# Four projections taken row chunk by row chunk in front of a scan on VectorE

### Which function is being tuned?

```python
xm = xa[:, :, None] + sx[:, :, None] * (maa_stack + xxx)
xk, xw, xv, xr, xg = (xm[:, :, j] for j in range(5))
w = jnp.exp(-jnp.exp(time_decay + jnp.tanh(xw @ td_w1) @ td_w2)).reshape(b, l, h, s_)
r = (xr @ Wr.T).reshape(b, l, h, s_)
k = (xk @ Wk.T).reshape(b, l, h, s_)
v = (xv @ Wv.T).reshape(b, l, h, s_)
g = jax.nn.silu(xg @ Wg.T)
...
def step(s, rkvw):
    r_t, k_t, v_t, w_t = rkvw
    a = k_t[..., :, None] * v_t[..., None, :]
    out = jnp.einsum('bhi,bhij->bhj', r_t, u * a + s)
    s = a + w_t[..., :, None] * s
    return (s, out)
```

### What does the change do?

It projects one chunk of output rows at a time ("lines") in the order of LINES, four of them ahead of the scan and twelve, with the four sums of r*u*k, inside the stream of products that runs beside the scan. For that all five mixes are made first, in four buffers. The stream grows from 120 products to 160 (48 of projections, 4 sums, 108 of keys and values), its first ten stand ahead of the first read of states, and the rest is spread over the reads. v is stored chunk by chunk, three of the stores behind the repeats of pairs 3, 8 and 9. Eighteen loads of weights stand ahead and sixteen beside the repeats. The key tile of one head moves to the later tiles (PRE_SLOTS). GpSimd weighs keys and values in smaller steps between its copies.

```diff
--- before.py
+++ after.py
@@ -61,7 +61,7 @@
 
 
 NE = 20
-PRE_SLOTS = 18
+PRE_SLOTS = 17
...
 FIRST_EARLY = 2 * RING
-PACED = FIRST_EARLY + 2
-LOAD_BESIDE = {3 + 2 * i: PACED + i for i in range(12)}
+PACED = 18
+LOAD_BESIDE = {p: PACED + i for i, p in enumerate((2, 4, 6, 7, 9, 10, 12, 13, 15, 16, 18, 19, 21, 22, 24, 25))}
+STORED_BEHIND = {3: 1, 8: 2, 9: 3}
+
+
+LINES = [("v", 0), ("k", 0), ("v", 1), ("r", 0), ("k", 1), ("r", 1), ("s", 0), ("v", 2), ("v", 3), ("s", 1), ("k", 2), ("r", 2),
+         ("k", 3), ("r", 3), ("g", 0), ("g", 1), ("s", 2), ("s", 3), ("g", 2), ("g", 3)]
+LINE_AT = {line: n + 1 for n, line in enumerate(LINES)}
+LINES_AHEAD = 4
...
-    r_used = {W_V: (proj_mm, C), W_K: (proj_mm, 2 * C), W_R: (proj_mm, 3 * C), W_G: (proj_mm, 4 * C), W_O: (wo_mm, C),
+    line_mm, wo_mm, fk_mm, fr_mm, fv_mm = sem("line_mm"), sem("wo_mm"), sem("fk_mm"), sem("fr_mm"), sem("fv_mm")
+
+
+    r_used = {W_V: (line_mm, LINE_AT["v", 3]), W_K: (line_mm, LINE_AT["k", 3]), W_R: (line_mm, LINE_AT["r", 3]),
+              W_G: (line_mm, LINE_AT["g", 3]), W_O: (wo_mm, C),
...
+    m += [early_sb(f"m{i}", [P, C, N]) for i in (2, 3)]
...
+    states = [sx, s.below_og]
 
     flat_decay = decay[:, 0, :, :].rearrange("p b t -> p (b t)")
...
-    inputs = {W_V: m[1], W_K: m[0], W_R: m[1], W_G: m[0], W_O: og, W_FK: ffn_k, W_FR: ffn_r, W_FV: key_sq}
+    inputs = {W_V: m[1], W_K: m[2], W_R: m[3], W_G: m[0], W_O: og, W_FK: ffn_k, W_FR: ffn_r, W_FV: key_sq}
...
-    BA = [psum[:, c // 2, (c % 2) * N:(c % 2) * N + N] for c in range(C)]
+    TD_B = [psum[:, 2 + c // 2, (c % 2) * N:(c % 2) * N + N] for c in range(C)]
     BF = [bank[i] for i in (0, 1, 6, 7)]
-    MIX_B = [[psum[:, first + c // 2, (c % 2) * N:(c % 2) * N + N] for c in range(C)] for first in (0, 4, 0, 6, 0)]
-    GATE_B = [s.K_B, s.V_B]
+    MIX_B = [[psum[:, first + c // 2, (c % 2) * N:(c % 2) * N + N] for c in range(C)] for first in (0, 4, 0, 4, 0)]
+    LINE_B = [s.K_B, s.V_B] * (LINES_AHEAD // 2) + bank[0:2] * ((len(LINES) - LINES_AHEAD) // 2)
     k_out, v_out = s.k_out, s.v_out
...
-    PRODUCTS = C * (4 + 2 * len(RECUR_HEADS))
-    RECUR_PRODUCTS = [min(PRODUCTS, PRODUCTS * max(p - AHEAD, 0) // NP) for p in range(NP + READ_LAG + 1)]
+    STREAM = [(kind, c, kc) for kind, c in LINES[LINES_AHEAD:] for kc in (range(C) if kind != "s" else range(C - 1, C))]
+    LINE_PRODUCTS = len(STREAM)
+    STREAM += [("early v", 2, c) for c in range(C)]
+    STREAM += [("early " + kind, head, c) for head in RECUR_HEADS for kind in "kv" for c in range(C)]
+    FIRST = 10
+    RECUR_PRODUCTS = [min(2 * p, FIRST) if p <= READ_LAG + 2 else
+                      min(len(STREAM), FIRST + (len(STREAM) - FIRST) * (p - READ_LAG - 2) // (NP - READ_LAG))
+                      for p in range(NP + READ_LAG + 1)]
 
     def recur_outs(u):
 
-        ends = [(kind, head, C * n + C - 1) for n, (kind, head) in
-                enumerate([("g", 1), ("g", 2), ("g", 3), ("v", 2)] + [(kind, head) for head in RECUR_HEADS for kind in "kv"])]
         low, high = (RECUR_PRODUCTS[2 * v] for v in (max(u - 1, 0), u))
         if u == NU:
-            high = PRODUCTS
-        return [(kind, head) for kind, head, end in ends if low <= end < high]
+            high = len(STREAM)
+        return [(kind, at) for kind, at, c in STREAM[low:high] if c == C - 1]
...
+
+    def store_values(sp, c):
+
+        sp.wait_ge(line_out, LINE_AT["v", c])
+        sp.dma_start(v_home[c, :, :].rearrange("(n b) t -> b n t", b=JQ), v_t[:, c, :]).then_inc(v_stored[c], 16)
 
     def repeat_values(sp, p):
 
@@ -639,23 +656,31 @@
             sp.dma_start(dst, src).then_inc(mix_const_loaded, 16)
         for n in range(2, 6):
             s.load_early(sp, n)
-        for n in range(6, 12):
+        for n in range(6, PACED):
             s.load_early(sp, n)
         sp.dma_start(sel_r[:, :, :], ins.sel_r).then_inc(sel_loaded, 16)
         sp.dma_start(heads[:, :], ins.heads).then_inc(sel_loaded, 16)
-        for n in range(12, PACED):
-            s.load_early(sp, n)
-        for c in range(C):
-            sp.wait_ge(proj_out, C + c + 1)
-            sp.dma_start(v_home[c, :, :].rearrange("(n b) t -> b n t", b=JQ), v_t[:, c, :]).then_inc(v_stored[c], 16)
+        store_values(sp, 0)
+        sp.wait_ge(td_mm, C + 1)
         for p in range(NP):
             repeat_values(sp, p)
+            if p in STORED_BEHIND:
+                store_values(sp, STORED_BEHIND[p])
             if p in LOAD_BESIDE:
                 s.load_early(sp, LOAD_BESIDE[p])
         for n in range(UNITS_BEHIND):
             s.load_unit(sp, n)
         for n in range(PACED + len(LOAD_BESIDE), len(EARLY)):
             s.load_early(sp, n)
+
+    def weigh_keys(pool, c):
+        pool.wait_ge(uk_ready, c + 1)
+        pool.wait_ge(line_out, LINE_AT["r", c])
+        nc.gpsimd.tensor_tensor(ruk[c], ruk[c], seqs(r_t, c), ALU.mult).then_inc(ruk_ready, 1)
+
+    def weigh_values(pool, c):
+        pool.wait_ge(line_out, LINE_AT["s", c])
+        nc.gpsimd.tensor_tensor(og[:, c, :], og[:, c, :], v_t[:, c, :], ALU.mult).then_inc(diag_ready, 1)
 
     def gpsimd(pool):
         s.clear_words()
...
@@ -669,17 +694,34 @@
                 pool.wait_ge(scanned, (u - 1) * 2)
             nc.gpsimd.tensor_copy(inflow[u % 2][:, :, :, 0], state0[:, c, q * JQ:q * JQ + JQ, :]).then_inc(first_set, 1)
             if u == 1:
-                pool.wait_ge(mixed, len(MIXES))
-                for k in range(C):
-                    pool.wait_ge(proj_out, 3 * C + k + 1)
-                    pool.wait_ge(uk_ready, k + 1)
-                    nc.gpsimd.tensor_tensor(ruk[k], ruk[k], seqs(r_t, k), ALU.mult).then_inc(ruk_ready, 1)
-            if u == 2:
-                for k in range(C):
-                    pool.wait_ge(sums_out, k + 1)
-                    nc.gpsimd.tensor_tensor(og[:, k, :], og[:, k, :], v_t[:, k, :], ALU.mult).then_inc(diag_ready, 1)
+                weigh_keys(pool, 0)
+            elif u == 2:
+                weigh_keys(pool, 1)
+                weigh_values(pool, 0)
+            elif u == 3:
+                weigh_values(pool, 1)
+            elif u == 4:
+                weigh_keys(pool, 2)
+                weigh_keys(pool, 3)
+            elif u == 5:
+                weigh_values(pool, 2)
+                weigh_values(pool, 3)
 
     def scalar(act):
+        def line_done(act, kind, c):
+            at = LINE_AT[kind, c]
+            act.wait_ge(line_mm, at)
+            if kind == "g":
+                act.wait_ge(diag_ready, c + 1)
+                act.wait_ge(v_stored[c], 16)
+            to = {"v": v_t, "k": k_t, "r": r_t, "s": og, "g": gate}[kind]
+            nc.scalar.activation(to[:, c, :], LINE_B[at - 1], ACT.Silu if kind == "g" else ACT.Copy).then_inc(line_out, 1)
+
+        def key_bonus(act, c):
+            act.wait_ge(line_out, LINE_AT["k", c])
+            act.wait_ge(mixed, len(MIXES))
+            nc.scalar.activation(ruk[c], seqs(k_t, c), ACT.Copy, scale=col(V_U, c)).then_inc(uk_ready, 1)
+
         def read_out(c):
             act.wait_ge(read_mm, PC * (c + 1))
             nc.scalar.activation(og[:, c, :], READ_B[c % 2], ACT.Copy).then_inc(og_ready, 1)
...
         nc.scalar.activation(tw, BB[0][0:DD, :], ACT.Tanh).then_inc(td_tanh, 1)
         s.early_value_out(act, 1)
         act.wait_ge(zero_ready, 1)
-        nc.scalar.activation(decay[:, :, :, 0], zeros[:, :, :], ACT.Copy).then_inc(zeroed, 1)
-        for c in range(C):
-            act.wait_ge(td_mm, 2 + c)
-            nc.scalar.activation(gate[:, c, :], BB[c], ACT.Exp, bias=col(V_DECAY, c)).then_inc(td_exp, 1)
+        line_done(act, "v", 0)
+        nc.scalar.activation(decay[:, :, :, 0], zeros[:, :, :], ACT.Copy).then_inc(decayed, 1)
+        for c in range(C):
+            act.wait_ge(td_mm, 3 + c // 2 * 2)
+            nc.scalar.activation(k_t[:, c, :], TD_B[c], ACT.Exp, bias=col(V_DECAY, c)).then_inc(td_exp, 1)
             act.wait_ge(td_exp, c + 1)
-            nc.scalar.activation(decay[:, c, :, 1:L], seqs(gate, c)[:, :, 0:L - 1], ACT.Exp, scale=-1.0
-                                 ).then_inc(proj_out, 1)
+            nc.scalar.activation(decay[:, c, :, 1:L], seqs(k_t, c)[:, :, 0:L - 1], ACT.Exp, scale=-1.0
+                                 ).then_inc(decayed, 1)
 
         s.prepare_table(act, ACT.Silu)
-        act.wait_ge(proj_out, C)
-        for n in range(1, len(MIXES) - 1):
-            f = MIXES[n]
-            dst = {MIX_K: k_t, MIX_V: v_t, MIX_R: r_t}[f]
-            for c in range(C):
-                act.wait_ge(proj_mm, C * (n - 1) + c + 1)
-                nc.scalar.activation(dst[:, c, :], BB[c], ACT.Copy).then_inc(proj_out, 1)
-                if f == MIX_K and c == C - 1:
-                    act.wait_ge(mixed, len(MIXES))
-                    act.wait_ge(proj_out, 3 * C)
-                    for k in range(C):
-                        nc.scalar.activation(ruk[k], seqs(k_t, k), ACT.Copy, scale=col(V_U, k)).then_inc(uk_ready, 1)
```

(189 more changed lines are left out.)

1 line of the change is left out of this document (removed).

### What does the profiler show before the change?

How to read it: one execution, slowest core, us unless ns; L and a number is a source line. 1 busy time by engine, 2 the same in 40 slices (tenths; PEclk the granted TensorE clock), 3 DMA queues, 4 the chain that set the end, 5 groups by cost and what they waited for, 6 DMA issues and landing times.

```text
span 426.3 us, 7289 instructions; the slowest of 8 cores (423.4 to 426.3 us)
## 1 busy us (share of the span) xinstructions
PE 411.9 (97%) x2714; PEld 363.2 (85%) x2714; DVE 295.5 (69%) x582; ACT 216.4 (51%) x525; POOL 31.9 (7%) x31
## 2 busy tenths in 40 slices
PE   7999999999999999999999999998999999999996
PEld 5768887767666688889899999987899999999996
DVE  0673287999999558517578676866677877589642
ACT  1515232121223526414777767774777787589631
POOL 0000035333431000000000000000000000000000
PEclk9999988999999999889999999999999999999899
DMA  7999765677748231113144335442153344616301
GB/s 200 338 323 337 204 201 151 188 199 231 213 152 231 90 93 52 53 51 100 50 138 142 118 107 183 158 153 95 49 167 132 103 145 144 208 48 193 104 2 49
DMA packets 20657, 62.80 MB, mean 147 GB/s; under 512 B 2064, under 2 KB 3216, under 8 KB 20624
## 3 DMA queue, kind: packets, MB, share of 16 engines
q1 hardware_dynamic: 19984, 61.63, 46.1%
q10 hardware_dynamic: 640, 0.72, 0.7%
HBM read 61.29 MB, written 1.05 MB: 146 GB/s over the span
## 4 chain that ended last, share of the span: by engine, by line
PE 74%; DVE 15%; issue 4%; ACT 4%; DMA 1%; DVEq 0%
PE psum L1521 15%; PE psum L1470 14%; PE psum L971 12%; PE psum L1487 4%; PE psum L446 3%; PE psum L1506 3%; PE psum L458 3%; PE psum L415 3%; PE psum L431 3%; DVE r_inflow L828 2%; DVE r_sx L838 2%; DVE r_m L838 2%; PE psum L1041 2%; DVE w_lo L339 2%; PE psum L1496 1%
## 5 line engine op out<-in xcount | busy, mean ns | idle before, releaser
L339 DVE TENSOR_TENSOR w_lo<-raw,w_hi 128x1024 fp32r<-128x1024 f32 x60 | 72.6, 1221 | 6.5 <-ACT w_hi L333 3.1
L333 ACT ACTIVATE w_hi<-raw 128x1024 fp32r<-128x1024 f32 x60 | 62.2, 1054 | 0.0
L1470 PE MATMUL psum<-a_h_hi,w_hi 128*128 128x256 f32 (+1 forms) x192 | 57.9, 302 | 1.7 <-ACT a_h_hi L1308 1.4
L1521 PE MATMUL psum<-a_c_hi,w_hi 128*128 128x256 f32 x192 | 54.8, 286 | 0.9 <-DVE a_c_lo L343 0.7
L1470 PE MATMUL psum<-a_h_hi,w_lo 128*128 128x256 f32 (+1 forms) x192 | 54.4, 283 | 0.0
L1521 PE MATMUL psum<-a_c_hi,w_lo 128*128 128x256 f32 x192 | 54.1, 282 | 0.0
L1521 PE MATMUL psum<-a_c_lo,w_hi 128*128 128x256 f32 x192 | 54.1, 282 | 0.0
L1470 PE MATMUL psum<-a_h_lo,w_hi 128*128 128x256 f32 (+1 forms) x192 | 52.9, 283 | 0.0
L446 PE MATMUL psum<-r_ctx,whole 128*128 128x256 f32 x160 | 40.6, 386 | 0.9 <-ACT k L388 0.9
L458 PE MATMUL psum<-raw,r_ctx 128*128 128x256 f32 x160 | 40.5, 387 | 0.5 <-ACT r_gate L752 0.5
L1470 PEld LDWEIGHTS psum<-a_h_hi,w_hi 128*128 128x128 f32 x192 | 36.8, 192 | 3.5 <-ACT a_h_hi L1308 1.7
(11 more groups left out here) (182 smaller groups left out, 862.1 us busy)
## 6 DMA issues: line engine op xcount, KB each, us to landing
raw<-in_weights SPq DMA_DIRECT2D x78, 512.0 KB, 3.6
whole<-in_weights SPq DMA_DIRECT2D x18, 512.0 KB, 12.6
r_v_rep<-v_home SPq DMA_DIRECT2D x32, 256.0 KB
r_ctx<-in_ctx SPq DMA_DIRECT2D x1, 512.0 KB, 8.1
v_home<-r_gate SPq DMA_DIRECT2D x4, 128.0 KB
out<-x SPq DMA_DIRECT2D x2, 256.0 KB, 2.1
r_mix_td<-in_mix_td SPq DMA_DIRECT2D x1, 448.0 KB, 11.0
x<-in_x ACTq DMA_DIRECT2D x1, 256.0 KB, 6.2
```

What stands on the lines that cost most here:

```text
L333: nc.scalar.activation(w_high[slot][:, :], raw[slot][:, :], ACT.Copy).then_inc(w_hi, 1)
L339: nc.vector.tensor_tensor(w_low[slot][:, :], raw[slot][:, :], w_high[slot][:, :].bitcast(F32), ALU.subtract).then_inc(w_lo, 1)
L1470: mm = nc.tensor.matmul(dst, wp[a][:, off + c * P:off + c * P + P], src[b][:, c, 0:width], start=n == 0, stop=n == len(order) - 1)
L1521: mm = nc.tensor.matmul(out_bank(c), wp[a][:, PIECE + c * P:PIECE + c * P + P], src[b][:, :], start=first and c % 2 == 0 and i == 0, stop= ...
```

### What were the times without the change?

| | before |
|---|---|
| time, median of 3 runs | 428.18 us (427.77 to 429.53) |
| profiled execution, its time | 428.07 us |
| its span on the slowest core | 426.3 us (cores 423.4 to 426.3) |
| TensorE busy | 411.9 us, 97% |
| VectorE busy | 295.5 us, 69% |
| ScalarE busy | 216.4 us, 51% |
| mean granted clock, slowest core | 0.98 |
| DMA | 62.80 MB, mean 147 GB/s |

### What did the forecast say?

The prediction took TensorE and VectorE together to bound the recurrence, with TensorE the sole bound after the change. It summed 428.2 - 4.3 (idle or slow time) + 1.6 (new waits) = 425.5 us, range 420.5 to 430.5.

### Did it help?

Slower: a run takes 2.3% more time than it did.

| | before | after |
|---|---|---|
| time, median | 428.86 us (427.77 to 429.53, and one run of 475.40) | 438.61 us (437.71 to 438.99, 4 runs) |
| ratio after to before without that run, 95% interval | | 1.0233 (1.0199 to 1.0267) |
| profiled execution, its time | 428.07 us | 437.71 us |
| its span, slowest core | 426.3 us | 435.6 us |
| TensorE's named waits, 20 to 160 us, slowest core | 2.8 us | 12.8 us |

The kernel is 2.3% slower. From W_O to the end both kernels take 276.1 us on the slowest core (426.3 - 150.16 and 435.6 - 159.48), so all of the 9.3 us is lost in front of it. By the mean of the eight cores W_O begins 8.7 us later (157.7 us, 148.9 us before).

What follows compares the result with a forecast made beforehand.

Steps and rivals of the forecast that it cites:

- The gain is no more than the time in which it was idle or slow: TensorE between 60 and 150 us: 2.4 us idle plus 1.9 us lost at clock 0.81, together at most 4.3 us gained.
- only change their place: Stream beside the scan: grows from 120 to 160 products; the 40 more, 18 us of TensorE, are moved and none removed.
- New waits take back about 1.6 us: First read waiting for VectorE, later lines for GpSimd and two banks, repeats behind loads: together 1.6 us lost again.
- the first read that waits for VectorE: TensorE's first read of states: now waits for VectorE, one of several new waits expected to cost 1.6 us together.
- VectorE begins about 8 us sooner and would be through near 123 us: Recurrence: only one chunk of v and of k must be ready, so VectorE ends near 123 us instead of 139.
- pace of 2.3 us a pair: VectorE in the recurrence: 60/26 = 2.3 us a pair, taken from 76 to 136 us; 32 pairs need 74 us.
- TensorE becomes the sole bound: Recurrence: with 160 products beside the scan, TensorE alone limits it, where TensorE and VectorE bounded it together before.
- The rival, a lower clock for a denser stream: Some 35 us of the recurrence at clock 0.81: 6.6 us more, ending near 432 us; slower by over 0.5%: 0.18.

### Why was the prediction wrong?

**The main cause.** The change made TensorE wait. Its waits between 20 and 160 us rose from 4.2 to 9.8 us by the mean of the eight cores, 5.6 us of the 8.7 us by which the next stage, the projection W_O, begins later; on the slowest core they rose from 2.8 to 12.8 us. The longest there, 7.4 us, stands at the first read of states, which waits for VectorE, which waits for v to come back from HBM. The projections that used to run while v was stored to HBM and read back, until the first read at 73.3 us, were put behind that read; ten products were left ahead of it, some 4.3 us of work, and they were done at 49.1 us, when the first inflow had not even begun (49.4 us). With 28 products ahead of the read in place of ten, the wait in front of it was gone on all eight cores and the kernel took 1.007 times the time of the kernel before, instead of 1.023 times; on four cores of one die it was 2.0 us behind the kernel before (427.3 and 425.3 us) instead of 7.2 us. With no load of weights among the first ten repeats besides, four cores took 421.7 us beside 429.1 us for the change and 420.4 us for the kernel before on the same chip, and 427.6 us beside 425.4 us on another.

**"The gain is no more than the time in which it was idle or slow", 4.3 us.** This bound held: no kernel with the new order was shown to be faster than the kernel before. But the 40 products do not "only change their place": the change also issues the products of the third and the fourth mix apart, which had run side by side. Before and after:

```profile
35.00 2.00 PE L993 MATMUL psum<-r_xc,r_mix 32*128 32x256 f32 x16
```

```profile
25.49 1.99 PE L1025 MATMUL psum<-r_xc,r_mix 32*128 32x256 f32 x8
...
30.34 1.99 PE L1025 MATMUL psum<-r_xc,r_mix 32*128 32x256 f32 x8
```

That is 2.0 us more of TensorE on each core, a term that the prediction did not have, and about what was left of the loss when the waits were gone. That it is this rest is worked out and not tried.

**"New waits take back about 1.6 us."** This is the step that failed. The prediction named the first read that waits for VectorE, and gave it no time of its own; the waits rose by 5.6 us a core and by 10.0 us on the slowest. Most of the largest could be sized from the kernel before: store, repeats, second inflow, both pairs weighed.

```profile
43.31 2.47 SPq L650 DMA_DIRECT2D v_home<-r_gate  x4
...
48.83 2.48 SPq L629 DMA_DIRECT2D r_v_rep<-v_home  x4
...
58.03 0.69 DVE L828 TENSOR_TENSOR r_inflow<-r_k_t,r_v_rep 128x508 f32<-128x508 f32 x1 [1.34 <-DMA r_v_rep<-v_home]
...
61.47 2.19 DVE L846 TENSOR_TENSOR r_sx<-r_sx,r_r_t 128x512 f32<-128x512 f32 x2
```

From the first store to the second inflow, which had to wait for its repeat, are 14.7 us, and both pairs were weighed 5.6 us later, at 63.7 us: 20.3 us from the store to the first possible read. In the changed kernel v is stored at 35.7 us, which puts the read at 56.0 us (measured: 56.5 us), and the products ahead of it end at 49.1 us: 6.9 us of the 7.4 us. The loads of weights in front of the store lengthen the trip: the first repeat was issued 7.8 us after it, while the DMA share was 1.00 from 30 to 38 us, and with six loads fewer ahead the same took 3.4 to 3.6 us on all cores. That edit gave back little time, since those loads then stood among later repeats.

**"VectorE begins about 8 us sooner and would be through near 123 us."** It began 6.6 us sooner, at 49.4 us, but its last scan started at 143.8 us, 6.4 us later than before. The forecast took its pace of 2.3 us a pair from a stretch where the repeats were in time. In the changed kernel it waited 16.7 us for repeats (1.3 us before), most of them ahead of 76 us, where loads of weights, the stores of three more chunks and the repeats share one queue. Moving loads away from the first repeats alone gave little (four cores of one die 6.1 us behind the kernel before, 7.2 us with the change), because the first wait stayed. With 28 products ahead VectorE still waited 12 to 20 us a core for repeats, but TensorE had work meanwhile, and most of the loss was gone.

**"TensorE becomes the sole bound."** That holds from 87 us on, where the chain of waits is TensorE and VectorE waits for its reads. It does not hold between 49 and 87 us, and what TensorE does not do there is not made up later, since it has no slack afterwards.

**The rival, a lower clock for a denser stream.** In this form it did not come: on the slowest core the granted clock was 1.0 from 90 to 180 us with TensorE near 100% busy. What came is a low clock behind idle time: 0.50, which is 1.2 GHz, from 54 to 60 us behind the hole of 7.4 us, and 0.54 from 67 to 70 us behind one of 2.8 us. By the windows this costs 0.5 x 3.5 us + 0.1 x 2 us + 0.46 x 3 us = 3.3 us, against about 2.7 us that the kernel before loses at 0.81 from 57 to 71 us on the same core, a net 0.6 us. Over eight cores the clock between 40 and 160 us fell from 0.978 to 0.955, 0.0225 x 120 us = 2.7 us at most, and a part of that falls into the holes, where nothing runs. Of the 8.7 us, 5.6 us of waits and 2.0 us of mixes leave about 1.1 us for the clock, an estimate; no run separates it. With 14 products of no use put into the first hole nothing was won back: four cores of one die took 435.3 us beside 425.4 us for the kernel before. The Trainium skill says under "TensorE: Matmul & The Clock Gate", Part 1, that the clock gate's default is the throttled state and that activity releases it; the rows of 0.50 behind both holes agree.

### What carries over to other kernels?

Before products are moved behind a point where an engine waits for a round trip, lay the trip's own length (here store, repeat, two pairs of scans: 20.7 us from the store at 35.75 us to the first read at 56.5 us) against the work that is left ahead of that point (here 13.3 us, up to 49.1 us); the difference is idle time, and an engine that is busy almost everywhere else has no slack to make it up. "The engine is the bound" is an average: ask it of every stretch that the change makes shorter. When instructions are put in a new order, look also whether those that ran side by side still do. And loads queued ahead of a transfer on the critical path lengthen it, but moving six of them behind it gave little here: what they delay next counts too.

### What did the runs show of the hardware?

The store of the first chunk of v, 128 KB, took 3.4 to 3.6 us on the eight cores, from its issue to that of the repeat which waited for it, with 12 of the early loads of 512 KB issued ahead, and 4.7 to 7.8 us with 18. With 18, on core 0, the wait ended at 43.5 us, and the DMA share from 42 to 44 us was only 0.04, so its last part is not transfer. The Trainium skill puts a fixed cost of about 2 us on a DMA, most of it the write receipt of the target memory, HBM being the heaviest ("DMA: Bandwidth & Descriptors", Anatomy of one DMA, written for transfers issued by GpSimd); this one, issued by SyncE, agrees in kind.

The granted clock has a third value beside 0.5 and 1.0: 0.81, in the kernel before from 57 to 71 us on cores 0 to 3, in step. The Trainium skill tells under "TensorE: Matmul & The Clock Gate", Part 1, of a peak-current limiter that takes a whole die to 13/16 (0.8125) of the clock when several of its cores run dense matmuls, and holds it while the load lasts. The value and the step over a die agree, and where the cores of the changed kernel idled between 50 and 66 us, 0.81 did not come. That it holds while the load lasts does not agree: in the kernel before TensorE was busy for 95.9 of the 98 us from 72 to 170 us on core 0, at a granted clock of 1.00. Nor did it come everywhere without the holes: with 28 products ahead it came on cores 0 to 3 of one chip, from 51 us on, but not on cores 0 to 3 of two other chips (there with later loads too), at 1.00 from 52 to 64 us.

A granted clock of 0.50 also came without any idle time ahead of it: in the changed kernel core 7 ran at 0.50 from 40 to 43 us, and core 4 from 41 to 44 us, and in the kernel before core 4 from 44 to 46 us and core 7 from 44 to 47 us. In the changed kernel 8 of the 15 us ahead of it went to products with 32 or 64 rows of weights (mixes and the decay's second small product). The other six cores did not show it there. Whether the small products bring it was not tried.

Products with 32 rows of weights ran two at a time where those of two mixes, which use different rows, were issued in turn: 16 records in 2.00 us, against 8 records in 1.99 us for one mix by itself.
